# Transformer decoder layer, one core: cross attention's query and key weights combined once, and the masks added on VectorE

## The chip, the cores and the metric

The kernel runs on one core of one Trainium2 chip. The metric is the device time of one execution in microseconds. Before the change three runs took 2329.36, 2329.88 and 2326.74 us, median 2329.36 us. The engines of the core are TensorE (PE in the profile; PEld is its weight load), VectorE (DVE), ScalarE (ACT), GpSimd (POOL) and SyncE (SP, which only issues DMAs here).

## The reference, cut to what matters

Sixteen batches of 256 tokens with 512 features pass one decoder layer: causal self attention, cross attention over a context of 256 tokens, and a mixture of eight experts, each followed by a layer norm. Both attentions have 16 heads of 32 features. The two parts that the change touches are

```
# self attention (scores of one head: 256 x 256)
scores = einsum('bhse,bhte->bhst', q, k) / sqrt(32)
scores = scores + triu(-inf, k=1)
weights = softmax(scores)

# cross attention; the same 32 x 32 weights Wq, Wk, Wv for every head
q = einsum('nqhd,ed->nqhe', queries, Wq)
k = einsum('nkhd,ed->nkhe', keys, Wk)
v = einsum('nkhd,ed->nkhe', values, Wv)
energy = einsum('nqhd,nkhd->nhqk', q, k)
energy = where(mask == 0, -1e20, energy)
attn = softmax(energy / sqrt(512))
out = einsum('nhqk,nkhd->nqhd', attn, v).reshape(n, ql, 512) @ Wo.T + bo
```

## The kernel before, in words

The kernel has two phases. `attention_phase` does both attentions and writes the rows and router logits to DRAM; `expert_phase` routes tokens and runs the experts. The change is in the first alone.

The attention phase is software pipelined over batches. Body `i` has two slots of 16 steps each (`p` = 0 to 15): the first goes with the self attention heads of batch `i`, the second with the cross attention heads of batch `i-1`. Bodies run from -1 to 17; 3 to 14 are a loop on every engine, the others are unrolled. At step `p` TensorE issues the scores of head `p+2` (`scores`, L390), the transposes of the probabilities of head `p` (L420), one piece of other work (`fill_first` or `fill_second`), and at every fourth step the weighted sums of a group of four heads (`weigh`, L437). VectorE at step `p` takes the row maxima of head `p+1` (`row_max`, L586), copies transposed probabilities out of PSUM (L603) and does its share of the other work; ScalarE at step `p` exponentiates head `p` (L730). Three PSUM banks hold scores, two hold transposed probabilities, and two more (`fill0`, `fill1`) are used in turn by the other work. The order on each engine is written out by hand, and every engine runs its own list in order, waiting on semaphores.

Masks: for a cross head TensorE first multiplies a bf16 identity with a bf16 mask tile of 128x512 (L400), which puts -1e20 or 0 into the score bank, and adds the two 128x256 score products to it (L403). For a self head it adds two products of the identity with a causal tile of 128x128 after the scores (L407). VectorE then reduces the bank to negated maxima: one TENSOR_REDUCE of 128x512 for a cross head (L591), one of 128x128 and one of 128x256 for a self head (L594, L595). ScalarE computes exp(score - max).

Precision: score products are made of high and low parts. A projection goes to a fill bank, ScalarE writes its rounded high part, VectorE the rest as low part (L628). SyncE then "stacks" the parts: for each attention and batch 16 DMAs for queries and 16 for keys, issued one after the other by `stack` (L326 to L335), which spread heads and parts over 128 partitions. The scores of head 0 wait for all 32 of them.

Other work in the first slot, for cross attention: key projection `kx0`, `kx1` (steps 0, 1; L475), transposes of the self attention output `x1t0`, `x1t1` (steps 2, 3), query projection `qx0`, `qx1` (steps 5, 6; L475), output projection `wox` (7, 8), value projection `vx` (9, 10; L514). The projections use 128x128 tiles that hold the 32x32 weights four times on their diagonal (`bdraw`, split into `bdq` and `bdk`). Cross stacking takes keys first, when `kx1` has been split, then queries, when `qx1` has. In the second slot: layer norm transposes `yt` (0, 1), self projections `q0`, `q1`, `k0`, `k1` (4 to 7, 24 products each; L486), output projection `wo` (9, 10), values `v` (12, 14; L549). Self stacking takes queries when `q1` is split, keys when `k1` is, and feeds the self heads whose scores begin at step 14.

Of the kernel before, what the change touches and what calls it, by code (L numbers as in the profile page):

```python
# [13 lines left out]
F32 = mybir.dt.float32  # L14
# [26 lines left out]
CAUSAL = -1.0e30  # L41
MASKED = -1.0e20
# [17 lines left out]
def parts(i):  # L60
# [12 lines left out]
    ("qx0", "prep", "split"), ("qx1", "prep", "split"),  # L73
# [75 lines left out]
def attention_phase(nc, io, x2_dram, acc_dram, logit_dram):  # L149
    ctx = ExitStack()  # L150
    with ctx:
# [3 lines left out]
        def sem(name):  # L155
# [8 lines left out]
        bdq = [sb(f"bdq_{p}", [P, P], F32R) for p in ("hi", "lo")]  # L164
        bdk = [sb(f"bdk_{p}", [P, P], F32R) for p in ("hi", "lo")]
# [5 lines left out]
        identb = sb("identb", [P, P], BF16)  # L171
        causal = sb("causal", [P, P], BF16)
# [43 lines left out]
        wscaled = sem("wscaled")  # L216
        pool_zero = sem("pool_zero")
# [40 lines left out]
                for t in (xln, x1, x1res, x2)]  # L258

# [49 lines left out]
        def _(sp):  # L309
# [75 lines left out]
        def _(pe):  # L385
            pe.wait_ge(consts_pool, 4)
            pe.wait_ge(wsplit, 6)
            pe.wait_ge(ld_w, 16 * (7 + 3 * HG))

            def scores(i, kind, h):  # L390
                n = heads_before(i, kind)
                s = score_bank(kind, h)
                if h == 0:
                    b = i if kind == "self" else i - 1
                    pe.wait_ge(stacked[kind], (b + 1) * 2 * HG * HG * 16)
                    if kind == "cross":
                        pe.wait_ge(mask_done, (b + 1) * TT)
                wait(pe, exped, turn_before(i, kind, h))
                if kind == "cross":
# [90 lines left out]

            def fill_first(i, p):
                have = parts(i)
                if p in (0, 1) and have["prep"]:
                    if p == 0:
                        pe.wait_ge(ctx_split, i)
                    head_projection(i, f"kx{p}", bdk, p)
# [11 lines left out]
                if p in (9, 10) and have["prep"]:  # L508
# [21 lines left out]
            def fill_second(i, p):  # L530
# [14 lines left out]
                if p in (12, 14) and have["qkv"]:  # L545
# [5 lines left out]
                    last.then_inc(is_full, 1)  # L551

# [22 lines left out]
        def _(dve):  # L575
# [6 lines left out]
            for n, bd in enumerate((bdq, bdk)):  # L582
                dve.wait_ge(wsplit_hi, 5 + n)
                nc.vector.tensor_tensor(bd[1][:], bdraw[:, n, :], bd[0][:].bitcast(F32), ALU.subtract).then_inc(wsplit, 1)

            def row_max(i, kind, h):  # L586

                dve.wait_ge(scored, heads_before(i, kind) + h + 1)
                s = score_bank(kind, h)
                if kind == "cross":  # L590
# [999 lines left out]
```

## Time and profile before

| | before |
|---|---|
| timed runs, median (lowest to highest) | 2329.36 us (2326.74 to 2329.88) |
| profiled execution's own time | 2323.3 us |
| its span | 2321.6 us |
| TensorE busy | 2054.3 us (88%) |
| VectorE busy | 1269.6 us (55%) |
| ScalarE busy | 1093.5 us (47%) |
| GpSimd busy | 376.0 us (16%) |
| mean granted TensorE clock | 0.964 of full speed |

The profile describes one execution, whose own time is 1.7 us more than its span. Busy time of TensorE is modelled: matmuls overlap, so the distance from one start to the next tells what one costs in a stream, not its duration. The whole execution falls into the attention phase (to 1453 us), the routing (to about 1540 us) and the experts.

### The profile page before, as it was taken

To read this page: it belongs to the slowest core of one execution; us is meant where nothing else is said; L and a number is where in the kernel's file an instruction comes from. 1 tells how busy PE (TensorE), PEld (TensorE's weight loads), DVE (VectorE), ACT (ScalarE), POOL (GpSimd) and SP (SyncE) were. 2 spreads that over 40 slices of the span, in tenths; PEclk is the share of its full clock that TensorE was granted. 3 is DMA by queue.
4 is the path that set the end of the run, shared out by engine and by line. 5 is a ranking of instruction groups with operands and counts; after the bars stand their busy time and mean duration, and the time that the engine had idled before them with its cause. 6 is when DMAs were issued, how large, how long until landed. Compare 5 with 4: busy or idle time off the path is not lost. (4 is left out here: it accounts for less than half of the span.)

```text
span 2321.6 us, 42991 instructions
## 1 busy us (share of the span) xinstructions
PE 2054.3 (88%) x13618; PEld 1551.1 (67%) x13618; DVE 1269.6 (55%) x2823; ACT 1093.5 (47%) x3109; POOL 376.0 (16%) x476
## 2 busy tenths in 40 slices
PE   3779999999999999999999986159999999999996
PEld 2556766766676776676676654048788787887884
DVE  1355566566566556656656664663534445444466
ACT  2345565565565556556556543023444444434442
POOL 1111121211111112112121110010110101101033
PEclk9889999999999999999999998569999999999998
DMA  5364655546456356455554632222324424243274
GB/s 156 80 148 104 149 140 126 142 122 149 118 135 170 98 146 157 109 146 134 131 136 122 144 87 68 80 81 101 114 76 137 140 90 131 86 137 112 90 245 176
DMA packets 202250, 291.00 MB, mean 125 GB/s; under 512 B 22088, under 2 KB 159688, under 8 KB 193608
## 3 DMA queue, kind: packets, MB, share of 16 engines
q1 hardware_dynamic: 194952, 272.32, 42.9%
q0 software_dynamic: 7232, 17.83, 2.9%
q8 instruction: 37, 0.61, 0.1%
q14 instruction: 29, 0.24, 0.0%
HBM read 122.16 MB, written 33.69 MB: 67 GB/s over the span
## 5 line engine op out<-in xcount | busy, mean ns | idle before, releaser
L730 ACT ACTIVATE pr<-scores,nmax 128x256 f32<-128x256 f32 (+1 forms) x1024 | 450.9, 454 | 133.6 <-DVE nmax L591 66.8
L420 PE MATMUL probsT<-ident,pr 128*128 128x128 f32 x1792 | 290.2, 279 | 74.2 <-ACT pr L730 72.5
L603 DVE COPY pt<-probsT 128x512 f32<-128x512 f32 (+1 forms) x320 | 201.8, 631 | 185.1 <-PE outT L437 169.9
L1451 ACT ACTIVATE h<-h,b1t 128x512 f32<-128x512 f32 x128 | 88.0, 687 | 401.6 <-PE h L1198 396.3
L1338 DVE TENSOR_TENSOR h_lo<-h,h_hi 128x512 fp32r<-128x512 f32 x128 | 88.7, 693 | 329.1 <-ACT h_hi L1455 329.1
L420 PEld LDWEIGHTS probsT<-ident,pr 128*128 128x128 f32 x1792 | 198.4, 141 | 105.1 <-ACT pr L730 77.7
L730 ACT ACTIVATION_READ_ACCUMULATOR pr<-scores,nmax 128x1 f32 x1024 | 214.9, 210 | 0.0
L591 DVE TENSOR_REDUCE nmax<-scores 128x2 f32<-128x512 f32 x256 | 174.2, 681 | 72.6 <-PE scores L403 72.3
L1168 PE MATMUL y<-w_hi,h_hi 128*128 128x512 f32 x512 | 205.8, 402 | 0.9 <-DVE h_lo L1338 0.3
L1198 PE MATMUL h<-fxt_hi,w_hi 128*128 128x512 f32 x512 | 199.9, 391 | 1.5 <-DVE fxt_lo L1327 1.5
L1168 PE MATMUL y<-w_hi,h_lo 128*128 128x512 f32 x512 | 199.8, 390 | 0.0
L1168 PE MATMUL y<-w_lo,h_hi 128*128 128x512 f32 x512 | 199.6, 390 | 0.0
L1198 PE MATMUL h<-fxt_lo,w_hi 128*128 128x512 f32 x512 | 199.3, 389 | 0.0
L1198 PE MATMUL h<-fxt_hi,w_lo 128*128 128x512 f32 x512 | 199.2, 389 | 0.0
L862 POOL COPY rspread<-rinv 128x256 f32<-128x256 f32 x128 | 53.2, 416 | 885.6 <-DVE rinv L607 885.6
L403 PE MATMUL scores<-ks_self,qs_self 128*128 128x256 f32 x512 | 131.0, 337 | 27.6 <-DMA ks_self<-kp_lo 27.3
L403 PE MATMUL scores<-ks_cross,qs_cross 128*128 128x256 f32 x512 | 152.2, 379 | 0.0
L739 ACT COPY pt<-probsT 128x384 f32<-128x384 f32 (+1 forms) x192 | 100.3, 522 | 79.7 <-PE probsT L420 79.5
L403 PEld LDWEIGHTS scores<-ks_self,qs_self 128*128 128x128 f32 x512 | 80.0, 191 | 61.3 <-issue 29.3
L549 PE MATMUL fill<-wv,xtf 128*128 128x512 f32 x256 | 119.6, 611 | 0.0
L745 ACT COPY rsb<-outT 128x256 f32<-128x256 f32 x128 | 47.9, 374 | 152.1 <-PE outT L446 151.6
L1496 POOL DMA_INDIRECT xin<-x_rows,nidx x32 | 42.8, 1336 | 462.7 <-DVE nrv L1306 455.4
(222 smaller groups left out, 4462.5 us busy)
## 6 DMA issues: line engine op xcount, KB each, us to landing
w1raw<-in_w SPq DMA_DIRECT2D x32, 1024.0 KB, 6.4
w2raw<-in_w SPq DMA_DIRECT2D x32, 1024.0 KB, 4.8
qs_self<-qp_hi SPq DMA_DIRECT2D x128, 128.0 KB, 2.5
qs_self<-qp_lo SPq DMA_DIRECT2D x128, 128.0 KB, 2.6
ks_self<-kp_hi SPq DMA_DIRECT2D x128, 128.0 KB, 2.7
ks_self<-kp_lo SPq DMA_DIRECT2D x128, 128.0 KB, 3.0
ks_cross<-kp_hi SPq DMA_DIRECT2D x128, 128.0 KB, 2.6
ks_cross<-kp_lo SPq DMA_DIRECT2D x128, 128.0 KB, 2.8
```

The costliest lines, as they stand in the source:

```text
L403: last = nc.tensor.matmul(s[:, t * T:(t + 1) * T], qs[kind][:, h, t * P:(t + 1) * P], ks[kind][:, h, :], start=kind == "self" and t == 0, ...
L420: last = nc.tensor.transpose(ptp[h % 2][:, col:col + P], pr[h % 2][:, t * T + k * P:t * T + (k + 1) * P], ident[:])
L549: last = nc.tensor.matmul(ps[:, :], xtf[:, c, t * P:(t + 1) * P], wv[:, c, :], start=c == 0, stop=c == C - 1)
L591: last = nc.vector.tensor_reduce(nmax[:, h, :], s[:, :].rearrange("p (t k) -> p t k", t=TT), AX.X, ALU.max, negate=True)
L603: nc.vector.tensor_copy(pt[h % HG][:, 0:w], ptp[h % 2][:, 0:w]).then_inc(copied[h % 2], 1)
L730: last = nc.scalar.activation(pr[h % 2][:, t * T:t * T + w], score_bank(kind, h)[:, t * T:t * T + w], ACT.Exp, bias=nmax[:, h, t:t + 1], a ...
L739: nc.scalar.copy(pt[h % HG][:, 0:w], ptp[1][:, 0:w]).then_inc(copied[1], 1)
L862: nc.gpsimd.tensor_copy(rspread[:, :, :].rearrange("p t (h d) -> p (t h) d", d=HD), rinv[:, g, :, :].rearrange("p t h -> p (t h)").unsquee ...
L1168: last = nc.tensor.matmul(yp[s][:, :], hp[k][a][:, s * P:(s + 1) * P], w2[g % 2][x][:, m, :], start=f == 0 and n == 0, stop=f == FC - 1 an ...
L1198: last = nc.tensor.matmul(hps[k][:, :], w1[g % 2][a][:, c, m * P:(m + 1) * P], xt[x][:, c, :], start=c == 0 and n == 0, stop=c == C - 1 an ...
L1338: nc.vector.tensor_tensor(hp[f % 2][1][:], h[:, :], hp[f % 2][0][:].bitcast(F32), ALU.subtract).then_inc(h_split, 1)
L1451: nc.scalar.activation(h[:, :], hps[f % 2][:, :], ACT.Gelu_apprx_tanh, bias=b1t[:, e, f:f + 1]).then_inc(gelu, 1)
```

## The change

The products `energy = (x Wq^T)(c Wk^T)^T` and `out = attn (c Wv^T) Wo^T` are regrouped. At the start TensorE multiplies, once, the query weights with the key weights (one 128x128 tile, `bdqk`) and the value weights with the four row blocks of the output weights. Afterwards the context is projected with `bdqk` where it was projected with `bdk`; the queries are the rows `x1` themselves, so the fills `qx0` and `qx1` are gone, and the stack takes their parts from `xt`, as soon as `x1t1` has been split; the cross values are the transposed context, so L514's products become transposes.

The mask products L400 and L407 are gone. The queries' scale has a negative sign, so that the banks hold negated scores, and VectorE adds the (now positive) mask and takes the row minimum with `tensor_tensor_reduce`, twice for each head, with the sum written back into the score bank; ScalarE exponentiates with scale -1. The self scores of the first query half are computed for 128 keys in place of 256. VectorE waits for `scored` with `hold` (a register computed and a plain wait ahead) in place of the wait on the instruction. GpSimd waits for the cross stack, not for `qx1`, before it overwrites `xt`.

```diff
 FILLS = ...
-    ("qx0", "prep", "split"), ("qx1", "prep", "split"),
 # SyncE
             def stack(kind, i, b):
-                q, k = (qp, qs[kind], (0, 1, 0, 1)), (kp, ks[kind], (0, 0, 1, 1))
-                for (src, dst, order), last in ((q, "q1"), (k, "k1")) if kind == "self" else ((k, "kx1"), (q, "qx1")):
+                q = (qp if kind == "self" else xt, qs[kind], (0, 1, 0, 1))
+                k = (kp, ks[kind], (0, 0, 1, 1))
+                for (src, dst, order), last in ((q, "q1"), (k, "k1")) if kind == "self" else ((k, "kx1"), (q, "x1t1")):
 # TensorE
-            pe.wait_ge(consts_pool, 4)
-            pe.wait_ge(wsplit, 6)
+            pe.wait_ge(consts_pool, 3)
+            pe.wait_ge(wsplit, 4)
...
-                if kind == "cross":
-                    nc.tensor.matmul(s[:, :], identb[:], maskb[:, :, :].rearrange("p t k -> p (t k)"),
-                                     start=True, stop=False, skip_group_check=True)
                 for t in range(TT):
-                    last = nc.tensor.matmul(s[:, t * T:(t + 1) * T], qs[kind][:, h, t * P:(t + 1) * P], ks[kind][:, h, :],
-                                            start=kind == "self" and t == 0, stop=True, skip_group_check=True)
-                if kind == "self":
-                    for t in range(TT):
-                        last = nc.tensor.matmul(s[:, t * (T + P):t * (T + P) + P], identb[:], causal[:],
-                                                start=False, stop=True, skip_group_check=True)
+                    w = P if kind == "self" and t == 0 else T
+                    last = nc.tensor.matmul(s[:, t * T:t * T + w], qs[kind][:, h, t * P:(t + 1) * P], ks[kind][:, h, 0:w],
+                                            start=t == 0, stop=True, skip_group_check=True)
...
+            def fuse_cross():
+                for n in range(3):
+                    last = nc.tensor.transpose(scp[0][:, n * P:(n + 1) * P], bdraw[:, n, :], ident[:])
+                last.then_inc(turned, 1)
+                pe.wait_ge(turned_sb, 1)
+                nc.tensor.matmul(scp[1][:, 0:P], bdturn[:, 1, :], bdturn[:, 0, :], start=True, stop=True).then_inc(fused, 1)
+                for c in range(C):
+                    nc.tensor.matmul(fused_wox[c][:, :], bdturn[:, 2, :], wo["cross"][:, c, :], start=True,
+                                     stop=True).then_inc(fused, 1)
...
-                if p in (5, 6) and have["prep"]:
-                    was_emptied(pe, i, f"x1t{p - 5}")
-                    head_projection(i, f"qx{p - 5}", bdq, p - 5)
...
-                        last = nc.tensor.matmul(ps[:, c * P:(c + 1) * P], ctxt[:, c, t * P:(t + 1) * P], bdraw[:, 2, :],
-                                                start=c == 0, stop=True, skip_group_check=True)
+                        last = nc.tensor.transpose(ps[:, c * P:(c + 1) * P], ctxt[:, c, t * P:(t + 1) * P], ident[:])
...
+                if p == 9 and isinstance(i, int) and i == FIRST:
+                    fuse_cross()
+                if p == 13 and isinstance(i, int) and i == FIRST:
+                    pe.wait_ge(fused_sb, 1 + C)
 # VectorE
-                dve.wait_ge(scored, heads_before(i, kind) + h + 1)
+                hold(dve, scored, heads_before(i, kind) + h + 1)
...
-                    last = nc.vector.tensor_reduce(nmax[:, h, :], s[:, :].rearrange("p (t k) -> p t k", t=TT), AX.X, ALU.max,
-                                                   negate=True)
-                else:
-                    nc.vector.tensor_reduce(nmax[:, h, 0:1], s[:, 0:P], AX.X, ALU.max, negate=True)
-                    last = nc.vector.tensor_reduce(nmax[:, h, 1:2], s[:, T:2 * T], AX.X, ALU.max, negate=True)
+                for t in range(TT):
+                    w = P if kind == "self" and t == 0 else T
+                    blocked = maskb[:, t, :] if kind == "cross" else causal[:, T - w:T]
+                    part = s[:, t * T:t * T + w]
+                    last = nc.vector.tensor_tensor_reduce(out=part, in0=part, in1=blocked, scale=1.0, scalar=TOP,
+                                                          op0=ALU.add, op1=ALU.min, accum_out=nmax[:, h, t:t + 1])
...
-                if p in (6, 7) and have["prep"]:
-                    low_pair(i, "qx", p - 6, qp)
 # ScalarE
-                                                bias=nmax[:, h, t:t + 1], accum_out=...)
+                                                scale=-1.0, bias=nmax[:, h, t:t + 1], accum_out=...)
...
-                if p in (6, 7) and have["prep"]:
-                    high_part(i, f"qx{p - 6}", pair(qp[0], p - 6))
...
+                if p == 9 and isinstance(i, int) and i == FIRST:
+                    fuse_cross()   # copies the five products out of PSUM
 # GpSimd, before it writes xt
-                    filled(pool, i, "qx1")
+                    if have["prep"]:
+                        hold(pool, stacked["cross"], i * 2 * HG * HG * 16)
```

The split of the weights ahead of everything loses its two `bdq`, `bdk` parts; `bdqk` is split at step 12 of body -1's second slot instead.

## Rows read from the trace of the kernel before

**Rows 1.** The page, part 1: busy time and share of the span of each engine, instructions.
```profile
PE 2054.3 (88%) x13618; PEld 1551.1 (67%) x13618; DVE 1269.6 (55%) x2823; ACT 1093.5 (47%) x3109; POOL 376.0 (16%) x476
```
**Rows 2.** Busy time by stretch; columns: stretch, its length, busy (count) by engine, clock, DMA.
```profile
1002.50:1025.02 22.52, 20.57 (x175) 17.15 (x173) 9.75 (x19) 14.55 (x49) 4.57 (x6) 1.00 0.20 74
1025.02:1049.39 24.37, 24.18 (x152) 16.13 (x151) 14.28 (x27) 10.32 (x38) 3.97 (x6) 1.00 0.79 172
1049.39:1061.12 11.73, 11.33 (x85) 8.22 (x85) 6.98 (x18) 6.78 (x24) 1.47 (x2) 1.00 0.17 56
1061.12:1086.37 25.25, 23.07 (x179) 15.89 (x178) 20.25 (x56) 15.98 (x62) 5.64 (x9) 1.00 0.81 187
```
**Rows 3.** Waits of TensorE, whole span: us in total, times, longest us.
```profile
PE probsT L420 <- ACT pr L730: 72.5, 131, 1.4
PE scores L403 <- DMA ks_self<-kp_lo: 27.3, 7, 15.9
```
**Rows 4.** TensorE in order of time: start us, us, line, tiles, count, [idle before].
```profile
1059.37 0.40 PE L403 MATMUL scores<-ks_self,qs_self 128*128 128x256 f32 x2
1059.61 0.28 PE L407 MATMUL scores<-causal,identb 128*128 128x128 bf16 x2
1059.73 0.39 PE L446 MATMUL outT<-ident,rspread 128*128 128x128 f32 x2
...
1042.27 0.60 PE L420 MATMUL probsT<-ident,pr 128*128 128x128 f32 x4
1042.71 0.38 PE L400 MATMUL scores<-maskb,identb 128*128 128x512 bf16 x1
...
1043.16 0.60 PE L420 MATMUL probsT<-ident,pr 128*128 128x128 f32 x4
```
**Rows 5.** TensorE in order of time: one cross value projection and what follows it.
```profile
1080.91 1.06 PE L514 MATMUL fill<-bdraw,ctxt 128*128 128x128 f32 x8
1081.72 0.48 PE L403 MATMUL scores<-ks_self,qs_self 128*128 128x256 f32 x2
```
**Rows 6.** The self stack: VectorE's split of q1, SyncE's issues, TensorE's first self head.
```profile
1025.02 0.69 DVE L628 TENSOR_TENSOR qp_lo<-fill,qp_hi 128x512 fp32r<-128x512 f32 x1 [3.50 <-ACT qp_hi L749]
1025.79 2.57 SPq L334 DMA_DIRECT2D qs_self<-qp_hi  x4
...
1041.60 5.12 SPq L334 DMA_DIRECT2D ks_self<-kp_lo  x8
...
1049.39 0.49 PE L403 MATMUL scores<-ks_self,qs_self 128*128 128x256 f32 x2 [0.19 <-DMA ks_self<-kp_lo]
```
**Rows 7.** The cross stack: VectorE's split of kx1, SyncE's last issues, TensorE's first cross head.
```profile
1061.12 0.69 DVE L628 TENSOR_TENSOR kp_lo<-fill,kp_hi 128x512 fp32r<-128x512 f32 x1 [1.44 <-ACT kp_hi L749]
...
1080.31 2.54 SPq L334 DMA_DIRECT2D qs_cross<-qp_lo  x4
...
1086.37 0.38 PE L400 MATMUL scores<-maskb,identb 128*128 128x512 bf16 x1
```
**Rows 8.** VectorE in order of time: row maxima, what follows them, operations with an accumulator.
```profile
1043.52 0.69 DVE L591 TENSOR_REDUCE nmax<-scores 128x2 f32<-128x512 f32 x1
1044.13 0.68 DVE L603 COPY pt<-probsT 128x512 f32<-128x512 f32 x1
...
1069.07 0.28 DVE L594 TENSOR_REDUCE nmax<-scores 128x1 f32<-128x128 f32 x1
...
1069.60 0.41 DVE L613 TENSOR_TENSOR ot_self<-outT,rsb 128x256 f32<-128x256 f32 x1
...
1471.19 0.47 DVE L1250 TENSOR_SCALAR_CACHE_REDUCE hits<-probt,cand 128x256 bf16<-128x256 f32 x1
1471.59 0.09 DVE L1250 DVE_READ_ACCUMULATOR hits<-probt,cand 128x1 bf16 x1
1471.59 0.47 DVE L1250 TENSOR_SCALAR_CACHE_REDUCE hits<-probt,cand 128x256 bf16<-128x256 f32 x1
```
**Rows 9.** VectorE by form: a scan of 128x256; columns count, busy us, mean ns, idle before.
```profile
L1277 DVE TENSOR_TENSOR_SCAN slot<-sel,zero 128x256 f32<-128x256 f32 x1 | 0.7, 691 | 0.0
```

More of the change, by code:

```diff
@@ L40 @@
 EPS = 1e-5
-CAUSAL = -1.0e30
-MASKED = -1.0e20
+CAUSAL = 1.0e30
+MASKED = 1.0e20
+TOP = 3.0e38
 FIRST, LAST = -1, B + 1
@@ L170, in attention_phase @@
         ident = sb("ident", [P, P])
-        identb = sb("identb", [P, P], BF16)
-        causal = sb("causal", [P, P], BF16)
+        causal = sb("causal", [P, T], BF16)
         half = sb("half", [P, TT])
@@ L581, in _ @@
                                         ALU.subtract).then_inc(wsplit, 1)
-            for n, bd in enumerate((bdq, bdk)):
-                dve.wait_ge(wsplit_hi, 5 + n)
-                nc.vector.tensor_tensor(bd[1][:], bdraw[:, n, :], bd[0][:].bitcast(F32), ALU.subtract).then_inc(wsplit, 1)
             def row_max(i, kind, h):
-                dve.wait_ge(scored, heads_before(i, kind) + h + 1)
+                hold(dve, scored, heads_before(i, kind) + h + 1)
                 s = score_bank(kind, h)
-                if kind == "cross":
-                    last = nc.vector.tensor_reduce(nmax[:, h, :], s[:, :].rearrange("p (t k) -> p t k", t=TT), AX.X, ALU.max,
-                                                   negate=True)
-                else:
-                    nc.vector.tensor_reduce(nmax[:, h, 0:1], s[:, 0:P], AX.X, ALU.max, negate=True)
-                    last = nc.vector.tensor_reduce(nmax[:, h, 1:2], s[:, T:2 * T], AX.X, ALU.max, negate=True)
+                if kind == "self" and h == 0 and isinstance(i, int) and i == 0:
+                    dve.wait_ge(consts_pool, 3)
+                for t in range(TT):
[4 more added lines that the diff above has]
+                                                          op0=ALU.add, op1=ALU.min, accum_out=nmax[:, h, t:t + 1])
                 last.then_inc(maxed, 1)
@@ L673, in fill_second @@
                     low_pair(i, "qk"[(p - 5) // 2], (p - 5) % 2, (qp, kp)[(p - 5) // 2])
+                if p == 12 and isinstance(i, int) and i == FIRST:
+                    dve.wait_ge(wsplit_hi, 5)
+                    nc.vector.tensor_tensor(bdqk[1][:], bdraw[:, 0, :], bdqk[0][:].bitcast(F32), ALU.subtract).then_inc(wsplit, 1)
                 if p in (10, 11) and have["wo"]:
@@ L713, in _, with fuse_cross @@
                 if n < 2:
-                    nc.scalar.mul(raws[n], raws[n], float(HD) ** -0.5).then_inc(wscaled, 1)
+                    nc.scalar.mul(raws[n], raws[n], -float(HD) ** -0.5).then_inc(wscaled, 1)
                     act.wait_ge(wscaled, n + 1)
                 nc.scalar.copy(w[0][:, :, k * T:(k + 1) * T], raws[n]).then_inc(wsplit_hi, 1)
-            act.wait_ge(ld_w, 16 * (7 + 3 * HG))
-            nc.scalar.mul(bdraw[:, 0, :], bdraw[:, 0, :], float(D) ** -0.5).then_inc(wscaled, 1)
-            act.wait_ge(wscaled, 3)
-            nc.scalar.copy(bdq[0][:], bdraw[:, 0, :]).then_inc(wsplit_hi, 1)
-            nc.scalar.copy(bdk[0][:], bdraw[:, 1, :]).then_inc(wsplit_hi, 1)
+            def fuse_cross():
+                act.wait_ge(wsplit, 4)
+                act.wait_ge(turned, 1)
+                nc.scalar.copy(bdturn, scp[0][:, 0:3 * P].rearrange("p (n e) -> p n e", n=3)).then_inc(turned_sb, 1)
+                act.wait_ge(fused, 1)
+                nc.scalar.mul(bdraw[:, 0, :], scp[1][:, 0:P], -float(D) ** -0.5).then_inc(fused_sb, 1)
+                for c in range(C):
+                    act.wait_ge(fused, 2 + c)
+                    nc.scalar.copy(wo["cross"][:, c, :], fused_wox[c][:, :]).then_inc(fused_sb, 1)
+                act.wait_ge(fused_sb, 1)
+                nc.scalar.copy(bdqk[0][:], bdraw[:, 0, :]).then_inc(wsplit_hi, 1)
             def exponentiate(i, kind, h):
@@ L839, in _ @@
             nc.gpsimd.memset(ident[:], 0.0).then_inc(pool_zero, 1)
-            nc.gpsimd.memset(identb[:], 0.0).then_inc(pool_zero, 1)
             nc.gpsimd.memset(causal[:], 0.0).then_inc(pool_zero, 1)
-            pool.wait_ge(pool_zero, 3)
-            for t in (ident, identb):
-                nc.gpsimd.affine_select(out=t[:], in_=t[:], compare_op=ALU.not_equal, fill=1.0, base=0,
-                                        pattern=[[-1, P]], channel_multiplier=1).then_inc(consts_pool, 1)
-            nc.gpsimd.affine_select(out=causal[:], in_=causal[:], compare_op=ALU.is_ge, fill=CAUSAL, base=0,
+            pool.wait_ge(pool_zero, 2)
+            nc.gpsimd.affine_select(out=ident[:], in_=ident[:], compare_op=ALU.not_equal, fill=1.0, base=0,
+                                    pattern=[[-1, P]], channel_multiplier=1).then_inc(consts_pool, 1)
+            nc.gpsimd.affine_select(out=causal[:, P:T], in_=causal[:, P:T], compare_op=ALU.is_ge, fill=CAUSAL, base=0,
                                     pattern=[[-1, P]], channel_multiplier=1).then_inc(consts_pool, 1)
@@ L905, in body @@
                     filled(pool, i, "k1")
-                    filled(pool, i, "qx1")
+                    if have["prep"] and not have["qkv"]:
+                        hold(pool, stacked["cross"], i * 2 * HG * HG * 16)
                     nc.gpsimd.tensor_copy(xt[0][:, :, :], ctxt[:, :, :]).then_inc(ctx_high, 1)
```

17 lines of the change are left out of this document (11 added, 6 removed).

## The prediction, made before the changed kernel was run

> **What bounds the kernel now.** I read the page first: TensorE is busy for 88% of the span, VectorE for 55% [rows 1]. That is a mean over unlike phases, and the change touches only the attention phase, so I asked for busy time by stretch. One steady body of the loop takes 83.87 us, and I cut it at four events that the argument needs: the first cross scores, VectorE's split of `q1`, the first self scores, VectorE's split of `kx1`. The reader is to see that TensorE is busy 79.1 of the 83.87 us, at a granted clock of 1.00, while VectorE reaches 20.25 of 25.25 us in the last stretch alone [rows 2]. TensorE's largest wait is on ScalarE's probabilities, 72.5 us over the run, 2.0, 0 and 0.4 and 2.1 us in the four stretches; the next is on the last DMA of the self stack [rows 3].
>
> So TensorE seems to be the bound. But two chains of DMAs run beside it. The self stack starts when `q1` is split at 1025.02 us; SyncE issues its 32 DMAs one after the other, 0.64 us each (2.57 for four, 5.12 for eight); the last issue ends at 1046.72, lands 2.67 us later, and TensorE, 0.19 us idle, starts the first self head at 1049.39 [rows 6]. The stretch of 24.37 us is exactly that chain: TensorE and the DMAs finish together. The cross stack starts with `kx1` at 1061.12, its last issue ends at 1082.85; with the same 2.67 us it is complete at 1085.5, and TensorE comes at 1086.37 [rows 7]. Of the 25.25 us the chain needs 24.4: TensorE has only 0.9 us, say 1.0, more work than the chain lasts. A TensorE that gets faster in these two stretches, 59% of a body, meets the DMAs.
>
> **TensorE's part.** Per body, from start-to-start distances.
> - Cross head: mask plus two score products 0.45 us, two score products alone 0.24 [rows 4]. Saved 0.21, 16 times: 3.4 us. The weight load of a product that follows a transpose can show where the mask product hid it; low end 0.13.
> - Self head: two causal products 0.12 us [rows 4], 16 times 1.9 us. The score product shortened to 128 keys is one 256-key product of 0.12 us cut in half: it saves 0 to 0.06. An fp32 product of 128 columns takes 0.81/4 = 0.20 us [rows 5]; if the short form ran so, it would cost 0.08 more. I take 0, as its neighbours are paced alike.
> - Query projection: 12 products of 0.12 us, 1.4 us.
> - Values: a fill of 0.81 us [rows 5] becomes four transposes, 0.44 us [rows 4]; twice 0.37, 0.7 us.
>
> Sum 7.4 us a body. If TensorE alone set the time, 16 bodies would give 118 us.
>
> **Where it counts.** Stretch by stretch (heads and stalls are counted in the timeline of the same body, where 7 to 10 rows of each kind repeat those shown).
> - `kx1` to first cross scores, 25.25 us: ten self heads, both query fills, both value fills, 1.2 + 1.4 + 0.7 = 3.3 us of TensorE. The chain leaves 1.0. The queries' DMAs may now go before `qx1` would have been ready, but they stand behind the 16 of the keys on SyncE's queue, which is busy all the time; being ready earlier gives nothing. Realized: 1.0 (0.8 to 1.2).
> - `q1` to first self scores, 24.37 us: seven cross heads, 1.5 us. The chain leaves nothing. Realized: 0, and TensorE's wait on `ks_self<-kp_lo` grows to about 1.5 us in each body.
> - First cross scores to `q1`, 22.52 us: nine cross heads. Two lie in front of a stall on ScalarE (0.55 and 1.41 us) that absorbs them; seven count, 7 x 0.21 = 1.5 us (0.9 to 2.0).
> - First self scores to `kx1`, 11.73 us: six self heads; two lie in front of a 0.40 us stall on ScalarE, one behind the last event that `kx1` waits for. Three count: 0.4 us (0.2 to 0.8).
>
> Together 2.9 us, less 0.1 for longer row maxima below: 2.8 us a body (1.9 to 4.0).
>
> **VectorE's part.** Before, a cross maximum occupies VectorE 0.61 us (1043.52 to 1044.13), the two of a self head 0.53 us [rows 8]. The trace of before has no such operation with two tensors and an accumulator. From below: a plain two-tensor operation of 128x256, 0.41 us long [rows 8], with its successor 0.33 us behind if it overlaps as the others do. From above: the scan, 0.69 us [rows 9], about 0.60 start to start. Nearest is the compare-and-accumulate of 128x256: 0.40 us start to start with the accumulator's read between [rows 8]. I take 0.40, and 0.27 for 128 columns (0.13 us less, as VectorE needs 0.13 us for 128 elements by 0.28 against 0.41 us). Cross head 0.80 (+0.2), self head 0.67 (+0.14): +5.4 us a body, less 1.2 for the two low parts that go. In the stretch with the most VectorE work that is 10 x 0.14 - 1.2 = +0.2 on 20.25 us, under the chain's 24.4. The way from scores to maximum gets about 0.27 us longer for a cross head, of which the missing mask product gives back 0.21, and similarly for self: that is the 0.1 above. The `hold` adds register work ahead of the wait; it runs while the engine is busy with the operation before, so 0; where VectorE is idle it costs up to 0.1 us, and some three places a body count.
>
> The Trainium skill bears on this twice. The page "VectorE: DVE Perf Modes", section "The DRAIN you can't avoid", says that the next operation does not start until the pipe is empty. By it a cross head would cost 2 x (0.47 + 0.09) = 1.12 in place of 0.69 us, a self head some 0.3 more; the longest stretch would rise to 21.9 us, still under the chain, and the sum would come to about 2299. The trace disagrees with it: the copy begins at 1044.13, 0.08 us before the maximum of 1043.52 ends [rows 8].
>
> **ScalarE and GpSimd.** ScalarE loses two casts a body and gains nothing; it is behind TensorE in these stretches, 0. GpSimd now waits for the cross stack before `xt`; that is complete at 1085.5, and it writes `xt` only in the next second slot, some 8 us later: 0. If the stack were later than that, `q0` would start late.
>
> **Once.** At the start VectorE no longer waits for the small weights before its first statistics: 1.3 us saved (0 to 1.5). The fusing needs about 6 us of TensorE and ScalarE in turn (three transposes, one small product, four of 0.88 us, five copies); TensorE sits idle 15.9 us there, for the first self stack [rows 3], which was issued from splits that are earlier: 0, and 6 us at most if the cover is gone.
>
> **Sum.** Bodies 2 to 14 are full: 13 x 2.8 = 36.4. The two before have less work (1.0 and 1.8 us, an estimate from the same terms), the last two have unfilled cross heads, in which VectorE's 0.80 + 0.61 us cancel what TensorE saves: 0. With 1.3 at the start 40.5 us. Own time of the profiled execution 2323.3, so 2282.8, -1.74%. That execution lies 6.1 us below the median of the runs; the same share from 2329.36 gives 2289. With 1.9 and 4.0 us a body, 2301 and 2272.
>
> **Rivals.**
> - TensorE bounds everywhere: 118 us less, 2211. For it: 94% busy in a body. Against it: rows 6, where TensorE already waits for the stack, and SyncE's issue time, which the change leaves alone. It needs issues faster than 0.64 us.
> - Nothing comes of it: the stalls on ScalarE grow by what TensorE saves in the two short stretches, and the 1.0 us is eaten in the same way. Within 0.2% of before, 2325 to 2334. For it: of 2.8 us, 1.9 lie in stretches with such stalls.
> - Slower: `tensor_tensor_reduce` runs at the scan's pace, 0.60 us for 256 columns start to start and 0.33 for 128. A cross head then holds VectorE 1.20 us, in steps that last 1.1 to 1.3 us with a copy of 0.61 beside. Stretch of the first cross scores: four such heads behind one another, +0.6 each less 0.5 of idle time, +1.9; self heads between 1078 and 1086, where VectorE has no idle time: five x 0.40 - 1.0 of slack, +1.0; behind the first self scores +0.7. Less 0.6 of TensorE's gains: +3.0 a body, 13 bodies: +39, 2368. It decides from about 0.5 us per 256 columns on; at 0.40 it does nothing. Against it: a minimum needs no more of the lane than the compare-and-accumulate does.
>
> The page "DVE: opcode table, instruction layouts, handler registers and perf-mode slots", section "6. Datapath and trigger behaviour", speaks for this rival: a stage that reads back its own last result runs without a bubble, but one whose result is routed back to an earlier stage pays cycles for each element, and the scan runs at half throughput. The trace agrees for the scan, 0.69 us against 0.41; which of the two the new operation is, no row shows.
>
> **Chances.** What this measurement can tell from no change is about 0.2%, 4.7 us. The chains bound, 2272 to 2301: 0.52. TensorE gives more than that, up to the first rival: 0.08. A smaller gain, 2301 to 2325: 0.11. No change: 0.12. Slower: 0.17. So faster 0.71, same 0.12, slower 0.17. The range from 2255 to 2342 leaves out the first rival and most of the last; the likeliest case alone has 2272 to 2301.
>
> **What would show it.** In the changed trace: a body of 81.1 us; the stretches 24.3, 24.4, 11.4 and 21.0 us; TensorE waiting for `ks_self<-kp_lo` about 1.5 us and for `qs_cross` about 2.3 us in every body, together 50 us in the run where it was 11 beside the start; SyncE's issues still at 0.64; the new operation 0.48 us for 256 columns, 0.40 start to start. The prediction is wrong if TensorE does not wait for the stacks, or if VectorE's new operations stand further apart than 0.5 us.

## The result: slower by 1%, and TensorE's clock is in it

The changed kernel takes 2352.39 us (median of four runs, 2349.49 to 2358.73) against 2329.62 before (2326.74 to 2329.96): ratio 1.0101, 95% interval 1.0088 to 1.0114. The forecast was 2289 us, with a range up to 2342. The profiled execution took 2358.73 us, its span is 2356.7 us, 35.1 more than before's 2321.6.

First the page of the changed kernel, parts 1 and 2: busy time by engine, then the granted clock in 40 slices of the span.

```profile
PE 2002.2 (85%) x12543; PEld 1488.4 (63%) x12543; DVE 1317.0 (56%) x4070; ACT 1085.1 (46%) x3081; POOL 375.7 (16%) x474
...
PEclk9889999999999999999999988559999999999998
```

TensorE has 1075 matmuls less than in [rows 1] and is busy 52 us less, in a longer span. So it idles, or it was slowed. One steady body by the four stretches of [rows 2] tells which; two parts of its longest stretch stand below it (same columns: stretch, length, busy and count of PE, PEld, DVE, ACT, POOL, granted clock, DMA share, GB/s).

```profile
996.68:1024.87 28.19, 22.00 (x138) 13.65 (x138) 19.37 (x74) 14.75 (x57) 5.63 (x9) 0.88 0.72 168
1024.87:1046.60 21.73, 19.29 (x167) 15.84 (x166) 11.58 (x47) 15.10 (x53) 4.58 (x6) 1.00 0.22 79
1046.60:1070.89 24.29, 22.86 (x145) 15.27 (x144) 16.47 (x52) 10.74 (x38) 4.43 (x6) 1.00 0.77 173
1070.89:1081.98 11.09, 10.41 (x73) 7.59 (x73) 6.86 (x25) 6.05 (x22) 0.99 (x2) 1.00 0.18 61
1001.00:1006.16 5.16, 2.47 (x16) 2.04 (x17) 4.92 (x21) 3.23 (x14) 0.89 (x2) 0.82 0.89 201
1006.16:1011.68 5.52, 5.52 (x10) 2.24 (x9) 1.28 (x7) 1.45 (x6) 0.40 (x1) 0.55 0.86 195
```

Three stretches are near the forecast: 21.73 for 21.0, 24.29 for 24.4, 11.09 for 11.4. The fourth, from the split of `kx1` to the first cross scores, is 28.19 in place of 24.3. It holds 6.2 us in which TensorE idles, and it is the only one with a granted clock below 1.00: from 1006.16 on it is 0.55, that is nearly all of it at the lower level, 1.2 GHz. TensorE in order of time there (start us, length us, line, tiles, count, [idle before]):

```profile
1001.00 0.55 PE L417 MATMUL probsT<-ident,pr 128*128 128x128 f32 x3
1001.30 0.48 PE L404 MATMUL scores<-ks_self,qs_self 128*128 128x128 f32 x2
1001.62 0.38 PE L443 MATMUL outT<-ident,rspread 128*128 128x128 f32 x2
1003.34 0.54 PE L417 MATMUL probsT<-ident,pr 128*128 128x128 f32 x3 [1.34 <-ACT pr L748]
1003.64 0.47 PE L404 MATMUL scores<-ks_self,qs_self 128*128 128x128 f32 x2
1005.46 0.90 PE L417 MATMUL probsT<-ident,pr 128*128 128x128 f32 x3 [1.35 <-ACT pr L748]
1006.16 6.09 PE L456 MATMUL fill<-wox,ot_cross 128*128 128x512 f32 x8
1011.68 0.80 PE L404 MATMUL scores<-ks_self,qs_self 128*128 128x128 f32 x2
...
1012.64 3.60 PE L456 MATMUL fill<-wox,ot_cross 128*128 128x512 f32 x8
```

These are steps 5 to 8 of the self part. In steps 5 and 6 the kernel before had the query projections `qx0`, `qx1`; now nothing stands there, TensorE waits 1.34 and 1.35 us for ScalarE's probabilities, and behind the second wait it runs at half speed: the transposes take 0.90 us in place of 0.54, the eight products of `wox0` 6.09 us in place of the 3.60 that eight of the same form take at 1012.64. In the body shown that is 2.49 + 0.36 = 2.85 us on the path; all eleven bodies of the ruler below have a stretch at the lower level. What the waits are made of shows on VectorE at the same time:

```profile
1001.32 0.18 DVE L627 BATCH_NORM_AGGREGATE mv_y<-stats_y 128x2 f32<-128x6 f32 x1
1001.53 0.30 DVE L603 CUSTOM_DVE_ANT_0 scores<-scores,causal 128x128 f32<-128x128 f32 x1
1001.75 0.14 DVE L603 DVE_READ_ACCUMULATOR2_ANT nmax<- 128x1 f32 x1
1001.75 0.46 DVE L603 CUSTOM_DVE_ANT_0 scores<-scores,causal 128x256 f32<-128x256 f32 x1
1002.13 0.14 DVE L603 DVE_READ_ACCUMULATOR2_ANT nmax<- 128x1 f32 x1
```

The statistics of `y` (0.68 us, then the 0.18 us of the first row) stand ahead of the row maximum of the head for which TensorE waits. They stood there before as well, but then TensorE had twelve products of its own to do. The new operation itself is cheap: 0.38 us start to start for 256 columns, 0.22 for 128.

Over the run the waits for probabilities went from 72.5 us [rows 3] to 141.1 (waits of TensorE: us in total, times, longest):

```profile
PE probsT L417 <- ACT pr L748: 141.1, 155, 1.6
...
PE scores L404 <- DMA ks_self<-kp_lo: 40.6, 16, 11.2
```

SyncE's store of `x` to `x_rows` comes once a body and serves as a ruler. Between that of body 3 and that of body 14 lie 11 bodies, 1281.27 - 337.95 = 943.32 us, 85.76 each; before it was 1252.60 - 331.52, 83.73 each. So of the 35.1 us, 6.4 had gathered ahead of body 3, 22.2 in these eleven bodies, and 6.4 behind them.

```profile
337.95 0.42 SPq L367 DMA_DIRECT2D x_rows<-x  x1
1281.27 0.40 SPq L367 DMA_DIRECT2D x_rows<-x  x1
```

### The profile page after: what moved, and what is told of

It reads as the page before. It is cut to its first block and busy times, and to the rows that moved or that the text cites. A ratio compares the mean times of both kernels' runs of the same rounds, so it can differ in the third digit from the quotient of the medians.

```text
span 2356.7 us, 42304 instructions
## 1 busy us (share of the span) xinstructions
PE 2002.2 (85%) x12543; PEld 1488.4 (63%) x12543; DVE 1317.0 (56%) x4070; ACT 1085.1 (46%) x3081; POOL 375.7 (16%) x474
## 5 line engine op out<-in xcount | busy, mean ns | idle before, releaser
L417 PE MATMUL probsT<-ident,pr 128*128 128x128 f32 x1792 | 299.5, 285 | 143.9 <-ACT pr L748 141.1
L417 PEld LDWEIGHTS probsT<-ident,pr 128*128 128x128 f32 x1792 | 206.0, 144 | 183.9 <-ACT pr L748 129.1
L603 DVE CUSTOM_DVE_ANT_0 scores<-scores,maskb 128x256 f32<-128x256 f32 x512 | 206.1, 445 | 63.1 <-PE scores L404 61.2
L603 DVE CUSTOM_DVE_ANT_0 scores<-scores,causal 128x128 f32<-128x128 f32 (+1 forms) x512 | 171.6, 379 | 69.5 <-PE scores L404 68.1
L404 PE MATMUL scores<-ks_self,qs_self 128*128 128x128 f32 (+1 forms) x512 | 134.5, 346 | 40.6 <-DMA ks_self<-kp_lo 40.6
L404 PE MATMUL scores<-ks_cross,qs_cross 128*128 128x256 f32 x512 | 135.0, 346 | 14.1 <-DMA qs_cross<-xt_lo 14.1
L603 DVE DVE_READ_ACCUMULATOR2_ANT nmax<- 128x1 f32 x1024 | 143.9, 141 | 0.0
L456 PE MATMUL fill<-wox,ot_cross 128*128 128x512 f32 x256 | 142.2, 709 | 0.9 <-DVE ot_cross L622 0.9
```

What stands on the lines that cost most here:

```text
L404: last = nc.tensor.matmul(s[:, t * T:t * T + w], qs[kind][:, h, t * P:(t + 1) * P], ks[kind][:, h, 0:w], start=t == 0, stop=True, skip_gro ...
L417: last = nc.tensor.transpose(ptp[h % 2][:, col:col + P], pr[h % 2][:, t * T + k * P:t * T + (k + 1) * P], ident[:])
L456: last = nc.tensor.matmul(ps[:, :], ot[kind][:, c, t * P:(t + 1) * P], w[:, c, :], start=c == 0, stop=c == C - 1)
L603: last = nc.vector.tensor_tensor_reduce(out=part, in0=part, in1=blocked, scale=1.0, scalar=TOP, op0=ALU.add, op1=ALU.min, accum_out=nmax[: ...
```

## The experiments

Theory A: the loss is TensorE's clock, which falls behind waits that the removed products used to fill. Theory B: VectorE's longer way from scores to maximum slows the heads. Theory C: the `hold` ahead of the row maximum costs. Theory D: the missing query products alone bring the clock down. "Body" is the ruler above; "clock" is the mean granted clock from 340 to 1240 us of the profiled execution (0.96 there means 8% of the time at 1.2 GHz, the rest at 2.4). Each ratio is to the kernel before on the same chip.

| kernel | median us | ratio, 95% interval | body us | clock |
|---|---|---|---|---|
| before | 2329.62 beside the changed kernel, 2328.26 beside e1 to e4, 2328.84 beside e5 to e8, 2327.59 beside e9 to e11, 2325.31 beside e12 | 1 | 83.73 | 1.00 |
| changed | 2352.39 | 1.0101 (1.0088 to 1.0114) | 85.76 | 0.96 |
| e1_pairs_only | 2334.91 | 1.0020 (1.0007 to 1.0033) | 84.09 | 0.99 |
| e2_masks_only | 2321.10 | 0.9975 (0.9961 to 0.9989) | 83.82 | 0.99 |
| e3_hold_only | 2329.09 | 1.0000 (0.9987 to 1.0014) | 83.84 | 1.00 |
| e4_idle_filled | 2321.65 | 0.9968 (0.9955 to 0.9980) | 83.51 | 0.99 |
| e5_ln_late | 2314.73 | 0.9943 (0.9927 to 0.9960) | 82.71 | 0.98 |
| e6_wox_early | 2315.55 | 0.9940 (0.9920 to 0.9961) | 82.97 | 0.98 |
| e7_ln_late_before | 2324.25 | 0.9985 (0.9974 to 0.9996) | 83.42 | 1.00 |
| e8_both | 2316.03 | 0.9942 (0.9925 to 0.9958) | 82.78 | 0.97 |
| e9_late_filled | 2310.98 | 0.9922 (0.9906 to 0.9939) | 82.29 | 1.00 |
| e10_masks_ln_late | 2319.43 | 0.9971 (0.9960 to 0.9982) | 83.46 | 0.99 |
| e11_late_all_filled | 2308.40 | 0.9916 (0.9899 to 0.9933) | 82.32 | 1.00 |
| e12_before_delayed | 2355.61 | 1.0131 (1.0113 to 1.0149) | 86.05 | 1.00 |

**Each part alone (e1, e2) and the hold alone (e3).** e1 is the kernel before with the weights multiplied in pairs; e2 is before with both masks in VectorE's pass; e3 changes one line:

```
-                dve.wait_ge(scored, heads_before(i, kind) + h + 1)
+                hold(dve, scored, heads_before(i, kind) + h + 1)
```

> Only the weight pairs: query fills gone, values by transposes, masks and row maxima as before. Theory A (later row maxima and the missing query fills together leave TensorE idle in the cross stack's stretch, and its clock falls): with the old maxima the idle time stays short, the clock stays at 1.00 through the loop, and the body goes from 83.9 to about 83.0 us, as the stack leaves 1 us; 2312 to 2320 us in all. Theory B (the row-maximum path alone costs the time): the same, 2305 to 2318. Theory D (the missing query fills alone bring the clock down): the clock at half in every body and 2340 or more.

> Only the masks on VectorE and the halved self product; query fills and value products stay as before. Theory A: the query fills keep TensorE busy in the steps where it waits now, the clock stays at 1.00; later maxima cost about what the mask products save, 2325 to 2345 us. Theory B: VectorE has the two low parts besides, so slower than the changed kernel, 2355 or more.

> The kernel before with hold in place of the wait in row_max, nothing else. Theory A: 0.1 us in the few steps where VectorE sets the pace, 2330 to 2337 us. Theory C (the two waits of hold are the larger part of the loss): 2345 us or more.

The hold costs nothing: theory C is out. The masks alone make the kernel 0.25% faster, so theory B, a price of the row-maximum pass by itself, is out too. The pairs alone cost 0.2%, where theory A had 2312 to 2320 us: the clock did fall, in four of the eleven bodies, and so not in every body as theory D had it. Multiplied the two ratios give 0.9995; the measured one is 1.0101. Most of the loss belongs to neither part, it is in their combination. e2 came out below the 2325 to 2345 of theory A, and its clock falls too, in six of the eleven bodies. Two whole bodies of e2 (columns as above), one without a fall and one with:

```profile
914.69:997.20 82.51, 74.35 (x538) 53.55 (x537) 55.72 (x200) 47.56 (x169) 15.62 (x22) 1.00 0.56 138
997.20:1082.01 84.81, 76.04 (x538) 54.11 (x537) 55.59 (x200) 47.57 (x169) 15.61 (x22) 0.98 0.56 134
```

Its bodies without a fall take 82.4 to 83.1 us, against 83.73 before; with the falls its mean body is 83.82, no shorter, and in the profiled execution what is gained lies ahead of body 3, whose store of `x` stands at 327.24 us in place of 331.52. e1 shows the clock's share within one run as well: two of its bodies, the same stretch from the split of `kx1` to the first cross scores, the same count of 159 or 160 matmuls (columns as above).

```profile
982.51:1009.25 26.74, 22.46 (x160) 14.19 (x159) 18.64 (x54) 14.99 (x58) 5.63 (x9) 0.94 0.76 177
1067.59:1092.62 25.03, 20.76 (x159) 13.59 (x159) 18.63 (x54) 14.98 (x58) 5.64 (x9) 1.00 0.83 189
```

Where the clock stays up, the stretch is 0.2 us shorter than before's 25.25 [rows 2]; where it falls, 1.5 longer. The difference, 1.71 us, is that of TensorE's busy time (22.46 - 20.76 = 1.70).

**Work added to the idle steps (e4).** The changed kernel, with six products that nobody reads in each of steps 5 and 6:

```
+                if p in (5, 6) and have["prep"]:
+                    ...
+                    for m in range(2):
+                        for w, x in ((0, 0), (0, 1), (1, 0)):
+                            nc.tensor.matmul(fp[k][:, m * T:(m + 1) * T], bdqk[w][:], ...)
```

> The changed kernel, with six products of 256 columns that nobody reads at steps 5 and 6 of the first slot, where the query fills stood; they only fill idle time of TensorE. Theory A: the granted clock of the loop is back at 1.00, the first output projection takes 3.6 us in place of 6.1, and the run is 20 us or more faster than the changed kernel, 2320 to 2332 us, though TensorE does more. Theory B: as slow as the changed kernel or slower, 2350 to 2365.

192 matmuls more, and the kernel is 31 us faster: 2321.65 against 2352.39. Work that only takes time can't help by way of the DMA chains or VectorE's pass. In the body that I read, TensorE's waits of steps 5 and 6 shrink to 0.63 us each and `wox0` is back at 3.60:

```profile
983.74 0.54 PE L417 MATMUL probsT<-ident,pr 128*128 128x128 f32 x3 [0.63 <-ACT pr L755]
...
985.85 0.55 PE L417 MATMUL probsT<-ident,pr 128*128 128x128 f32 x3 [0.63 <-ACT pr L755]
986.24 3.60 PE L456 MATMUL fill<-wox,ot_cross 128*128 128x512 f32 x8
```

That the clock carries most of the loss is shown by this run. The added products are of the kind and number of `qx0` and `qx1`, which the change had removed as a saving.

Some falls are left (0.99), and they give the clock's price between bodies of the same instructions. Six of the eleven bodies take 82.4 to 82.9 us, the other five 84.0 to 85.5. One of each:

```profile
502.80:585.28 82.48, 73.42 (x530) 52.62 (x529) 54.28 (x198) 46.68 (x167) 15.61 (x22) 1.00 0.56 137
1001.73:1086.64 84.91, 75.14 (x530) 53.22 (x530) 54.28 (x198) 46.67 (x167) 15.60 (x22) 0.98 0.56 133
```

In the longer one the fall is not at `wox0`. It comes behind the wait for the self stack, the wait that the prediction put at 1.5 us a body, at no cost of its own; the eight products behind it take 5.29 us. In the shorter body that wait is 1.19 us, and the same eight take 3.60. e2's body of 84.81 us has it too (1.83 us of waiting, then 5.30).

```profile
1048.95 0.49 PE L404 MATMUL scores<-ks_self,qs_self 128*128 128x128 f32 x2 [1.91 <-DMA ks_self<-kp_lo]
...
1049.93 5.29 PE L562 MATMUL fill<-wv,xtf 128*128 128x512 f32 x8
```

**Useful moves: statistics later (e5), output products earlier (e6), e5's move in the kernel before (e7), both (e8).**

```
-                if p in (4, 5) and have["qkv"]:     # VectorE: ln_stats("y"); e5, e7, e8
+                if p in (6, 7) and have["qkv"]:
-                if p == 7 and have["qkv"]:          # VectorE: ln_apply("y"); e5, e7, e8
+                if p == 11 and have["qkv"]:
-                if p in (7, 8) and have["post"]:    # TensorE: wox0, wox1; e6, e8
+                if p in (5, 6) and have["post"]:
```

> The changed kernel with one thing moved: VectorE's statistics of y (the first LayerNorm of the next head pairs) go from steps 4 and 5 of the self part to steps 6 and 7, and their application from step 7 to step 11, so that they stand behind the row maxima of heads 6 and 7. Theory A (the loss is TensorE's clock, which falls after the idle that the matmuls of the probabilities wait for ScalarE in steps 5 to 7): the idle of 1.34 and 1.35 us before the probabilities shrinks by what the statistics held, some 0.5 us each; if that is enough, the eight 512-column products of the first output half go back from 6.09 to 3.60 us, the loop body from 85.8 to below 84, and the kernel is at 2305 to 2330. Rival 1 (idle of this size is made by the self chain as a whole, not by the statistics): waits and clock stay, 2345 to 2360. Rival 2 (the moved statistics make the later step late): the idle moves to steps 6 and 7, the clock falls one step later, 2345 to 2365.

> The changed kernel with the two halves of the cross output product (eight 512-column products of 3.60 us each) moved from steps 7 and 8 of the self part to steps 5 and 6, where TensorE waits for the probabilities. Theory A (clock): these products fill the idle of 1.34 and 1.35 us with work that is needed anyway, the clock stays at its full level through them, each half takes 3.60 us, and the stretch from the split of kx1 to the first cross scores goes from 28.2 to about 24.4 us: body 81.5 to 83.5, kernel 2285 to 2325. Rival 1 (the idle only moves to steps 7 and 8, where nothing is left to fill it, and the clock falls there): half clock in each body as now, but over shorter products, 2325 to 2350. Rival 2 (the products wait for the normalised cross output, which is not ready at step 5): a new wait on VectorE's or ScalarE's result ahead of them of over 1 us a body, 2345 to 2370.

> The kernel before with only the statistics of y moved as in e5_ln_late. Control: what the move is worth where the clock does not fall. Theory A: there the clock is at its full level through the loop already, so the move gives at most the idle ahead of steps 5 to 7, under 0.5 us a body, 2322 to 2332. Rival (the self chain sets the body and the move itself shortens it): 1 us a body or more, 2305 to 2316.

> The changed kernel with both moves, of e5_ln_late and of e6_wox_early. Theory A: no more than the better of the two where one alone already keeps the clock at its full level; the low end of both, 2280 to 2320. Rival (each move pushes work onto the chain of the later steps): slower than the better of the two by 0.5 us a body or more.

Either move turns the 1% loss into a gain of 0.6%; the same move in the kernel before is worth 0.15%, 4.6 us, the control's forecast. e5 gains 38 us on the changed kernel, 33 more. Those 33 are the clock and, besides, a delay that only shows where no query products cover it; this control doesn't part the two. Both moves together give no more than one. In e5 `wox0` is at 3.60 us, but the fall of the clock has only moved: the mean is 0.98, and in the body read it comes behind the next pair of waits, in steps 11 and 12:

```profile
986.10 0.55 PE L417 MATMUL probsT<-ident,pr 128*128 128x128 f32 x3 [1.24 <-ACT pr L748]
986.40 0.47 PE L404 MATMUL scores<-ks_self,qs_self 128*128 128x128 f32 x2
987.77 0.90 PE L417 MATMUL probsT<-ident,pr 128*128 128x128 f32 x3 [0.90 <-ACT pr L748]
988.60 1.51 PE L434 MATMUL outT<-pt,v_self 128*32 128x256 f32 x16
```

It costs less there, as behind it stand 0.55 and 0.86 us of work instead of 3.60. e6 shows the chain of the cross stack where the clock stays up: TensorE, ahead, waits for the stack as the prediction had it, and the stretch is 24.23 us.

```profile
1057.17:1081.40 24.23, 19.09 (x137) 12.65 (x138) 20.05 (x78) 15.61 (x60) 5.62 (x9) 1.00 0.80 178
```

```profile
1081.40 0.51 PE L404 MATMUL scores<-ks_cross,qs_cross 128*128 128x256 f32 x2 [1.47 <-DMA qs_cross<-xt_lo]
```

**The clock kept up everywhere (e9, e11), and the masks with the move (e10).** e9 is e5 with e4's unread products in steps 11 and 12; e11 has them in 5 and 6 as well; e10 is e2 with e5's move.

> The kernel of e5_ln_late plus six products of 256 columns, read by nobody, ahead of the matmuls of steps 11 and 12 of the self part each (0.74 us a step at full clock), where e5_ln_late's TensorE still waits 1.24 and 0.90 us for probabilities and its clock falls in each body (3.36 us of products for the gate scores' input take their time at half clock). Theory A (what is left of the loss is that second fall of the clock): half clock in the loop goes from 44 us to under 15, the body from 82.7 to 81.5 or less, 2295 to 2310. Rival (the work added costs what the clock gives, or the clock falls at the next idle, 1.62 us ahead of the probabilities of the cross part): 2310 to 2325.

> The masks alone (e2_masks_only) with the statistics of y moved as in e5_ln_late. It asks which of the two parts of the change is worth having once the move is made. If both parts give their saving then (TensorE's removed matmuls in pairs as well), this kernel is behind e5_ln_late's 2314.7 us by 0.3 to 1.2 us a body: 2316 to 2330. Rival (the weights in pairs give nothing, as in e1_pairs_only, and only thin TensorE's work out): level with it or better, 2300 to 2316.

> The kernel of e9_late_filled with the unread products at steps 5 and 6 too, as in e4_idle_filled: all four steps of the self part with long waits are filled. Theory A (the body is 81.1 us wherever the clock stays up, as the prediction's chains had it): half clock in the loop near 0, body 81.0 to 82.0, 2290 to 2308. Rival (added products delay the scores that ScalarE waits for): 0.3 us a body or more slower than e9_late_filled.

With the fall at steps 11 and 12 gone the body drops from 82.71 to 82.29, and the kernel by another 3.8 us, though the intervals of the two ratios overlap; filling 5 and 6 too adds nothing that the body shows. The forecasts of the bodies were missed: 81.5 or less for e9, and 81.0 to 82.0 for e11, which has 82.32. The times lie 1.0 and 0.4 us above their ranges. e10 lies 4.7 us behind e5, as forecast (the intervals of the ratios just touch), so with the move made the pairs give their part as well. One body of e11, the same four stretches:

```profile
968.35:992.99 24.64, 21.83 (x161) 15.34 (x162) 19.18 (x74) 14.54 (x56) 5.57 (x9) 1.00 0.81 185
992.99:1014.92 21.93, 19.31 (x167) 15.87 (x166) 11.78 (x47) 15.27 (x53) 4.57 (x6) 1.00 0.23 85
1014.92:1038.95 24.03, 22.84 (x144) 15.26 (x144) 16.23 (x52) 10.72 (x38) 4.17 (x6) 1.00 0.77 175
1038.95:1050.28 11.33, 10.66 (x73) 7.62 (x73) 7.11 (x25) 6.27 (x23) 1.25 (x2) 1.00 0.19 60
```

24.64, 21.93, 24.03, 11.33, against a forecast of 24.3, 21.0, 24.4, 11.4. This kernel holds all that the change does, and it is faster than both the kernel before and the changed one: 0.9916.

**Waits put into the kernel before (e12).** To see whether waits of this size are enough by themselves, VectorE does two more statistics in steps 4 and 5; nobody reads them.

```
+                    if have["post"]:
+                        for n in range(2):
+                            nc.vector.bn_stats(spare[:, 2 * (p - 4) + n, :], xln[:, p - 4, :])
                     ln_stats("y", xln, i + 1, p - 4)
```

> The kernel before, with none of the change: only two extra statistics operations of VectorE (0.68 us long each, some 0.6 start to start, results read by nobody) ahead of the y statistics in steps 4 and 5 of the self part, in the 13 full bodies. They make TensorE wait longer for the probabilities of steps 5 to 7 while its own work stays as it was. Direct cost where the clock stays up: 2 x 1.2 us a body less the idle that VectorE and ScalarE had, at most +1.5 us on the stretch from the split of kx1 to the first cross scores, 2330 to 2350 in all. Theory A (idle of 1 to 1.5 us in neighbouring steps is enough for the clock to fall, whatever kernel it stands in): half clock in the loop in most bodies where before had none, the first eight 512-column products after it above 5 us in place of 3.60, 2350 to 2375. Rival (the twelve query products that still stand in steps 5 and 6 keep the clock up): no half clock in the loop, each eight products at 3.60 us, at most the direct cost.

Here theory A, as I had worded it ("whatever kernel it stands in"), is wrong. The waits are longer than the changed kernel's, and the clock is 1.00 all through the loop:

```profile
1006.53 0.54 PE L421 MATMUL probsT<-ident,pr 128*128 128x128 f32 x3 [1.51 <-ACT pr L734]
...
1009.74 0.55 PE L421 MATMUL probsT<-ident,pr 128*128 128x128 f32 x3 [1.59 <-ACT pr L734]
1010.13 3.60 PE L460 MATMUL fill<-wox,ot_cross 128*128 128x512 f32 x8
```

So the rival holds in kind: the clock stays up. The kernel is slower by the delay itself, 2.3 us a body for four operations of some 0.6 us, where at most 1.5 was forecast. Its time lies in the range of theory A by luck, 5.6 us above that of the rival, which had the clock right. A wait is therefore not the trigger by itself. Here the twelve query products and the mask products still stand between the waits. The runs rank by that: all of these products there (before, e3, e7, e12) 1.00; one kind removed (e1, e2) 0.99; both removed (changed) 0.96. What TensorE did ahead of the fall, and in e12 over the same distance from `wox0`:

```profile
998.37:1004.30 5.93, 3.89 (x37) 2.54 (x35) 5.70 (x21) 3.93 (x16) 0.82 (x3) 1.00 0.83 190
1004.30:1006.16 1.86, 0.70 (x4) 0.70 (x5) 1.86 (x9) 1.67 (x8) 0.47 (x1) 0.51 0.88 196
```

```profile
1002.34:1008.27 5.93, 4.30 (x44) 3.44 (x36) 5.72 (x14) 2.83 (x11) 0.53 (x2) 1.00 0.89 202
```

TensorE is busy 3.89 of 5.93 us in the changed kernel, then its clock falls; in e12 it is busy 4.30 of 5.93, and the clock stays. That is one body of each, and the two differ in the kind and number of products as well. Which property of the work decides stays open.

## Why the prediction was wrong

The step that failed is the first one, and it is a missing term. I read "granted clock 1.00" in all four stretches of [rows 2] as a property of the stage and kept it for the changed kernel. Nothing in the sum, and none of the rivals, let TensorE's clock depend on what the change took away. The runs show in its place 1.2 GHz in every body of the loop, eight products at 6.09 us in place of 3.60, and 31 us back when unread products fill the gap (e4).

- **`kx1` to first cross scores, forecast 24.3: failed.** I removed 3.3 us of TensorE work from it and counted the DMA chain as the floor. The chain was a floor (24.23 in e6), but the waits for probabilities came on top of TensorE's work: 2.1 us before, 6.1 after, of which 2.7 in steps 5 and 6, where `qx0` and `qx1` had covered VectorE's statistics. I had written that being ready earlier "gives nothing"; I had not asked what the twelve products were the cover of. Then the clock fell. 28.19 measured; 24.64 with the clock up.
- **First cross scores to `q1`, 21.0: mis-sized.** 21.73, and 21.93 in e11. TensorE's busy time fell by 20.57 - 19.29 = 1.28 of the 1.5 forecast, but its idle rose from 1.95 to 2.44 us, with its longest wait for probabilities going from 1.41 to 1.63. The term 7 x 0.21 should have been 0.8: one more place where a stall on ScalarE took what TensorE gave.
- **`q1` to first self scores, 24.4, wait for `ks_self` about 1.5: right.** 24.29, with the wait at 1.44 in the body read.
- **First self scores to `kx1`, 11.4: right.** 11.09.
- **The rival of no change** named one half of what happened: the waits for ScalarE would grow by what TensorE saves. They did, from 72.5 to 141.1 us; it had no clock in it either, and so ended at 2334.
- **TensorE waiting about 2.3 us for `qs_cross` in every body: wrong in the changed kernel.** The last issue of the cross stack ends at 1018.36 and the first cross scores start at 1024.87: TensorE is the late one. In e6, with the wait at 1.47 in the body read, the step is as described.
- **VectorE's operation, 0.40 start to start: right in kind, a little high.** 0.38 for 256 columns, 0.22 for 128 (forecast 0.27). A self head holds VectorE 0.60 us and a cross head 0.77, against 0.67 and 0.80.
- **The hold, 0: right** (e3).
- **The slower rival, 2368: right in sign and near in size, wrong in cause.** It needed the operation at the scan's pace; it isn't.

The Trainium skill, page "DVE: opcode table, instruction layouts, handler registers and perf-mode slots", section "6. Datapath and trigger behaviour", has stages that read back their own last result run without a bubble, and the scan at half throughput. By its time the new operation goes with the former: 0.46 us for 256 columns, not the scan's 0.69 [rows 9]. The Trainium skill, page "VectorE: DVE Perf Modes", section "The DRAIN you can't avoid", has the next operation wait until the pipe is empty, and adds that one which is not held starts earlier. The prediction used the first half alone; the rows at 1001.75 and 1002.13 show the next one starting 0.08 us before the end, as in [rows 8].

The miss is 63 us. From the changed kernel to e11, which lets the clock stay up and takes the statistics out of the way, it is 44.0 us. Of the 19.4 left, the body is 16: 82.32 us in e11 against 81.1 forecast, 1.2 us in 13 bodies. In the body shown two stretches are longer than forecast, by 0.3 and 0.9 us, and two shorter, by 0.4 and 0.1. The rest I have not traced.

## What to carry to other kernels

Before a product is counted as saved, look at what it covers: in a step where an engine waits for a chain of others, the removed work comes back as a wait, and on TensorE possibly as half speed for what stands behind it. When a cut of TensorE's work makes a kernel slower, look at the granted clock by stretch before any other view, and test with unread products in the idle steps: work that nobody needs can make a kernel faster only by such a side effect. Then move real work, or the work that delays, into or out of the steps where TensorE waits, and see that the longest block of products doesn't stand right behind them; in e5 the fall only moved to shorter products, and that was worth 0.6% against the kernel before. A wait that a forecast books as free time of TensorE, as the one for the self stack here, belongs on the same list.

## What the hardware showed that was not expected

TensorE's clock fell to 1.2 GHz in the changed kernel although TensorE's longest idle time between the split of `kx1` and the fall was 1.34 us, with 0.77 us of matmuls (1003.34 to 1004.11) behind it; the fall cost 2.49 us on eight products of 512 columns (6.09 for 3.60). The Trainium skill, page "TensorE: Matmul & The Clock Gate", section "A second HAM failure mode: psum-queue depth-cycling", tells of another kernel, with bf16 products of 512 columns, that has small idle times between groups of matmuls, frequent enough that the clock swings between its two levels. The changed kernel agrees (0.88 in that stretch); e12, with waits of 1.51 and 1.59 us and 1.00, shows that waits as long don't have to do it. And the same code in one run may do either: e1's two bodies, at 0.94 and at 1.00.
